# Two attention layers rebuilt on 64-key blocks with two heads on the partitions, the position table added by TensorE in every score unit

## The edit

- Keys come in 64-key blocks. Two heads share a matmul's partitions: head one on rows 0 to 63, head two on rows 64 to 127, of operands and of scores. A pair of heads takes 256+192+128+64 = 640 columns (before, 768 for two heads).
- A sequence's scores are five units of 1024 columns (two PSUM banks). In layer 0 units alternate between the two `psS`; in layer 1 `psS[0]` is for `rank` and `psS[1]` for scores.
- Layer 1: the maxima enter as three more rows of the score matmul's operand (48+3), written there by a DMA. TensorE adds the table in all units (`ADDED` is empty), three bf16 parts for the scores and two for `rank`, against the identity. VectorE takes maxima by one `tensor_reduce` a unit.
- q and k have three buffers, the values three; values come from PSUM straight into their padded place by ScalarE (before: GpSimd). Hardware loops over steps are unrolled; normalisation runs two steps ahead. Tables come ready from DRAM (before: turned by TensorE).

```diff
-SROWS = 96
+HROWS = 48
-QW = 384
+BLK = 64
+NB = T // BLK
+PAIRS = H // 2
+UNITS = 5
+QKB, VB = 3, 4
+PAIR_BLOCKS = ((0, 0), (1, T), (3, 2 * T - BLK))
+RANK_BLOCKS = ((3, 0), (2, T), (0, 2 * T - BLK))
+ADDED = ()
...
+            def clip(n, i):
+                dve.wait_ge(exp_done, UNITS * n + i + 1)
...
+                dve.scalar_tensor_tensor(out=to, in0=to, scalar=CLIP_LO, in1=top, op0=ALU.max, op1=ALU.min).then_inc(clipped, 1)
...
+            def maxima(m, i):
+                dve.wait_ge(ranked, UNITS * m + i + 1)
+                dve.tensor_reduce(out=granules[:, 16 * i:16 * (i + 1)], in_=psS[0][:].rearrange("p a (g c) -> p (a g) c", c=BLK),
+                                  axis=AX.X, op=ALU.max).then_inc(maxed, 1)
...
+            def score_unit(n, i, ps, rows, done):
...
+                for w, p, b, at in cells:
+                    width = T - BLK * b
+                    for h2 in range(2):
+                        r = BLK * h2
+                        last = pe.matmul(ps[r:r + BLK, w, at:at + width], kb[r:r + rows, p, BLK * b:BLK * (b + 1)],
+                                         qb[r:r + rows, p, BLK * b:T], start=(w not in begun), stop=True, skip_group_check=True)
...
+            def score1(n, i):
+                c = UNITS * n + i
+                if i == 0:
+                    pe.wait_ge(m_in, 32 * (n - B + 1))
...
+                    pe.wait_ge(exp_done, c)
...
+                score_unit(n, i, psS[1], HROWS + 3, None)
+                for k in range(3):
+                    if i < 4:
+                        for b, at in PAIR_BLOCKS:
+                            for w in range(2):
+                                last = pe.matmul(psS[1][:, w, at:at + T - BLK * b], ident16[:], key_parts[:, k, pair_of(i, w), 0:T - BLK * b],
+                                                 start=False, stop=True, skip_group_check=True)
...
+            def rank(m, i):
...
+                    pe.wait_ge(maxed, UNITS * m + i)
...
+                for k in range(2):
+                    if i < 4:
+                        for w, p, b, at in cells:
+                            width = BLK * (b + 1)
+                            last = pe.matmul(psS[0][:, w, at:at + width], ident16[:], query_parts[:, k, p, T - width:T], start=False,
+                                             stop=True, skip_group_check=True)
```

More of the change, by code:

```diff
@@ L222, in build, with steps, weighed_by, added_by @@
         block = ctx.enter_context(nc.Block())
[L224 to L230, removed]
+        def steps(body, base=0):
+            for s in range(base, base + NS):
+                body(s, s == base, s == base + NS - 1)
+        def weighed_by(n, i):
+            return 3 * n + (1, 1, 2, 2, 3)[i]
+        def added_by(n, i):
+            return len(ADDED) * (n - B) + sum(a <= i for a in ADDED)
+        def pair_of(i, w):
+            return i // 2 + 4 * (i % 2) + 2 * w
         def routes_now(s):
-            return isinstance(s, int) and s % NS == NS - 2
+            return s % NS == NS - 2
         def spread_over(t, pattern):
@@ L286, in spread @@
             def spread(step):
+                if step >= 2:
+                    for n in (2 * step - 4, 2 * step - 3):
+                        sp.wait_ge(qk_in[n % QKB], 192 * (n // QKB + 1))
+                at = step - NS * layer[0]
                 for n, (scr, w) in enumerate(((scr_q, "q"), (scr_k, "k"))):
@@ L300, in load @@
+            def load(n):
+                if n >= QKB:
+                    sp.wait_ge(scored, UNITS * (n - QKB + 1))
+                for j, (scr, to) in enumerate(((scr_q, qs), (scr_k, ks))):
                     row = 0
                     for group in GROUPS:
-                        which = group[n]
+                        which = group[j]
                         step_of_parts = P * T * (which[1] - which[0] if len(which) > 1 else 0)
                         rows = DK * len(which)
[L305 to L308, removed]
@@ L520, in gates @@
[L520 to L539 removed]
+            low(0)
@@ L649, in tokens @@
             def tokens(step, t):
[L651 removed]
+                return X[:, step % NS * ST + t, :]
             layer = [0]
@@ L676, in normalise @@
                 dve.wait_ge(newt, 4 * step + 4)
-                if not (isinstance(step, int) and step == 0):
+                if step:
                     dve.wait_ge(xn_kept, 16 * step)
+                    dve.wait_ge(xn_turned, step)
                 for t in range(ST):
@@ L930, in _ @@
             split(NS)
-            for q in range(4):
-                maxima(0, q)
+            stream(1)
+            moments_of(NS + 1)
+            normalise(NS + 1)
+            for i in range(UNITS):
+                maxima(0, i)
             negate(0)
@@ L1045, in add_out_0 @@
-            def add_out_0(at):
-                add_layer1(0, at)
-            def add_out_1(at):
-                add_layer1(1, at)
-            steps(dve, body1, NS)
-            finish(1, 2 * B - 1)
-            add_out_1(NS - 1)
+                n = 2 * s
+                for u in range(2):
+                    ranks = not (last and u)
+                    m = n + u + 1 - B
+                    if ranks:
+                        maxima(m, 0)
+                    add_bias(n + u, 0)
+                    if ranks:
+                        maxima(m, 1)
+                    add_bias(n + u, 1)
+                    if not (first and u == 0):
+                        if last and u == 0:
+                            slots1()
+                        finish(1 - u, n + u - 1)
+                        add_out(n + u - 1)
+                    if u and s + 2 < 2 * NS:
+                        stream(s + 2 - NS)
+                        moments_of(s + 2)
+                    if ranks:
+                        maxima(m, 2)
+                    add_bias(n + u, 2)
+                    if u == 0 and not last:
+                        split(s + 1)
+                    if u and s + 2 < 2 * NS:
+                        normalise(s + 2)
+                    if ranks:
+                        maxima(m, 3)
+                    add_bias(n + u, 3)
+                    if ranks:
+                        maxima(m, 4)
+                        negate(m)
+                    add_bias(n + u, 4)
+                    if u and routes_now(s):
+                        choose()
+                    if u and last:
+                        blocks_and_weights()
@@ L1056, in weights_of @@
+            steps(body1, NS)
+            finish(1, TOTAL - 1)
+            add_out(TOTAL - 1)
             def weights_of(s):
@@ L1156, in turn @@
                     act.wait_ge(v_ps, 2 * step)
-                    if layer[0] and not (isinstance(step, int) and step == NS):
+                    if step > NS:
                         act.wait_ge(xnT_kept, 16 * (step - NS))
@@ L1369, in values_read @@
                 pe.wait_ge(logits_out, n)
-            def score(s, u, q, first):
-                if q == 0:
-                    pe.wait_ge(qk_in[u], 96 * (s + 1))
-                rows = SROWS
-                for half in range(2):
-                    if not (first and u == 0 and q == 0):
-                        pe.wait_ge(exp_done, 16 * s + 8 * u + 2 * q + half - 1)
-                    for i in range(2):
-                        h = 4 * (2 * half + i) + q
-                        pe.matmul(psS[half][:, i, 0:P], ks[u][0:rows, h, P:T], qs[u][0:rows, h, P:T], start=True, stop=True)
-                        last = pe.matmul(psS[half][:, i, P:QW], ks[u][0:rows, h, 0:P], qs[u][0:rows, h, :], start=True, stop=True)
-                    last.then_inc(scored, 1)
@@ L1473, in body @@
+                if n:
+                    weigh(n - 1, 1)
+                score(n, 1)
+                if n:
+                    weigh(n - 1, 2)
+                score(n, 2)
+                values_read(n + 2)
+                if n:
+                    out_project(1, n - 1)
                 if not last:
-                    if not first:
-                        pe.wait_ge(x_done, 2 * s - 1)
+                    if n:
+                        pe.wait_ge(x_done, n - 1)
                     turn(s + 1)
-                score(s, 0, 3, first)
@@ L1625, in _ @@
             values1(NS)
-            pe.wait_ge(heads_masked, 4)
-            pe.wait_ge(key_lo, len(PE_PAIRS))
-            pe.wait_ge(qk_in[0], 96 * (NS + 1))
-            for q in range(4):
-                rank(0, 0, q, ("ranks", 0, q - 1) if q else ("layer 0", 0, 0))
+            for i in range(UNITS):
+                rank(0, i)
             turn_maxima(0)
             def body1(s, first, last):
-                n = 2 * (s - NS)
-                score1(s, 0, 0, ("ranks", n, 3))
-                if not first:
-                    out_project(1, 2 * s - 1)
-                score1(s, 0, 1, ("scores", n, 0))
-                weigh(s, 0, 0, False, (0,))
+                n = 2 * s
+                m = n - B
+                rank(m + 1, 0)
+                score1(n, 0)
```

(44 more changed lines are left out.)

1012 lines of the change are left out of this document (476 added, 536 removed).

## What the kernel has to compute

```python
# 16 sequences of T=256 tokens, width 128, 16 heads of width 8
xn = layernorm(x);  x = x + attn0(xn) + top1_ffn(xn)        # layer 0
xn = layernorm(x);  x = x + attn1(xn) + top2_ffn(xn)        # layer 1
# attn0
scores = clip(einsum('bhtd,bhsd->bhts', q, k) * 8**-0.5, -10, 10)
attn   = softmax(scores + causal_mask);  out = (attn @ v) @ Wout.T
# attn1: 38 offsets back (0..32, 48, 64, 96, 128, 192)
scores = q . k[n - offset] * 8**-0.5 + pos_bias[offset, head]   # -inf where n < offset
out    = (softmax(scores) @ v * sigmoid(x @ Wgate.T + bgate)) @ Wout.T + bout
```

## Where the time went without the edit

| | before |
|---|---|
| median of 3 runs | 1155.18 us (1154.0 to 1162.87) |
| profiled execution: its own time, its span | 1156.15 us, 1154.2 us |
| granted TensorE clock, mean | 0.887 |
| PE, PEld, DVE, ACT, POOL busy | 75%, 53%, 58%, 32%, 29% |
| instructions | 25310 |
| the chain that ended last, by engine | issue 40%, POOL 17%, PE 17%, DVE 11%, DMA 8% |

### Profiler output for the unedited kernel

How to read it: one execution, slowest core, us unless ns; L and a number is a source line. 1 busy time by engine, 2 the same in 40 slices (tenths; PEclk the granted TensorE clock), 3 DMA queues, 4 the chain that set the end, 5 groups by cost and what they waited for, 6 DMA issues and landing times.

```text
span 1154.2 us, 25310 instructions
## 1 busy us (share of the span) xinstructions
PE 866.6 (75%) x8874; PEld 614.4 (53%) x8874; DVE 667.9 (58%) x2325; ACT 368.6 (32%) x691; POOL 333.2 (29%) x357
## 2 busy tenths in 40 slices
PE   3877786776724478787878888886873899999990
PEld 2444454444514156565655665654651788887650
DVE  5676767768713368787878777878660122222342
ACT  2434444343401123333333333332330333333330
POOL 5221221212683211202030303031775000000775
PEclk9888879888867679998999899988996999999995
DMA  7644223442334402130312121231212566665332
GB/s 232 174 124 121 74 72 103 123 124 69 88 100 115 109 11 82 30 90 24 88 38 80 42 67 57 52 59 31 77 62 71 156 192 188 197 186 152 106 98 69
DMA packets 127647, 113.46 MB, mean 98 GB/s; under 512 B 10941, under 2 KB 111114, under 8 KB 124522
## 3 DMA queue, kind: packets, MB, share of 16 engines
q1 hardware_dynamic: 121322, 99.91, 30.6%
q0 software_dynamic: 6272, 12.86, 4.1%
HBM read 70.70 MB, written 37.83 MB: 94 GB/s over the span
## 4 chain that ended last, share of the span: by engine, by line
issue 40%; POOL 17%; PE 17%; DVE 11%; DMA 8%; SPq 5%; ACT 1%; POOLq 0%; DVEq 0%; ACTq 0%
POOL tables L643 5%; POOL x_slots L614 4%; DMA tables<-in_L_ffn_w 4%; PE psN L1738 4%; POOL x_slots L544 3%; PE psN L1401 2%; DVE psS L905 2%; PE psS L1728 2%; POOL rstd L485 1%; PE psS L1565 1%; SPq L396 1%; POOL k_parts L498 1%; DMA ks<-scr_k 1%; PE psA L1348 1%; DVE xn L680 1%
## 5 line engine op out<-in xcount | busy, mean ns | idle before, releaser
L1189 ACT ACTIVATE wide_all<-psS 128x768 f32<-128x768 f32 x128 | 96.9, 809 | 107.2 <-PE psS L1382 106.9
L1401 PE MATMUL psN<-wide_all,ones_pad 128*32 128x256 f32 (+1 forms) x2048 | 121.4, 360 | 0.0
L1401 PE MATMUL psN<-wide_all,vpad 128*32 128x256 f32 (+1 forms) x2048 | 119.5, 355 | 0.2
L643 POOL DMA_INDIRECT tables<-y_slots,slots_at x64 | 61.7, 963 | 198.4 <-DMA y_slots<-tables 179.2
L905 DVE CUSTOM_DVE_ANT_0 psS<-psS,tables 128x256 f32<-128x256 f32 x256 | 118.3, 462 | 0.0
L699 DVE SCALAR_TENSOR_TENSOR wide_all<-wide_all,diagcap 128x1024 f32<-128x1024 f32 x64 | 78.4, 1225 | 64.0 <-ACT wide_all L1189 63.9
L1562 PE MATMUL psS<-qs,ks 96*128 96x128 bf16 (+1 forms) x512 | 108.0, 257 | 8.7 <-DVE smax L905 7.3
L903 DVE CUSTOM_DVE_ANT_0 psS<-psS,tables 128x128 f32<-128x128 f32 x256 | 82.0, 320 | 55.7 <-issue 55.6
L1275 ACT ACTIVATE wide_all<-psS 128x384 f32<-128x384 f32 x128 | 61.3, 490 | 160.6 <-PE psS L1551 160.3
L1565 PE MATMUL psS<-tables,flip 128*128 128x128 bf16 (+1 forms) x768 | 105.7, 256 | 0.0
L1324 ACT ACTIVATE wide_all<-psS,tables 128x256 f32<-128x256 f32 x160 | 62.8, 474 | 127.7 <-PE psS L1728 77.1
(11 more groups left out here) (265 smaller groups left out, 1682.4 us busy)
## 6 DMA issues: line engine op xcount, KB each, us to landing
tables<-in_L_ffn_w SPq DMA_DIRECT2D x80, 256.0 KB, 3.0
scr_q<-q_parts SPq DMA_DIRECT2D x32, 192.0 KB, 2.3
scr_k<-k_parts SPq DMA_DIRECT2D x32, 192.0 KB, 2.3
qs<-scr_q SPq DMA_DIRECT2D x32, 192.0 KB
ks<-scr_k SPq DMA_DIRECT2D x32, 192.0 KB
x_slots<-ones_sq SPq DMA_DIRECT2D x8, 640.0 KB, 6.7
tables<-x_slots SPq DMA_DIRECT2D x40, 128.0 KB, 2.3
y_slots<-tables SPq DMA_DIRECT2D x40, 128.0 KB, 3.0
```

The lines of the kernel that those rows point to most:

```text
L643: pool.indirect_dma_start(picked[:, t, k, :], None, y_slots, bass.IndirectOffsetOnAxis(ap=slots_at[:, k, t:t + 1], axis=0))\
L1189: act.activation(probs[q][:, 2 * half:2 * half + 2, :], psS[half][:, :, 0:QW], ACT.Exp, scale=SCALE).then_inc(exp_done, 1)
L1401: last = pe.matmul(psN[u][VW * g:VW * (g + 1), at + to[0]:at + to[1]], w, probs[q][:, g, cols[0]:cols[1]], start=(q == 0 and part == 0 and ...
```

## Measured

Slower: a run takes 7.1% more time than it did.

| | before | after |
|---|---|---|
| median of four runs each | 1157.65 us | 1240.1 us (1238.68 to 1244.44) |
| ratio to before | | 1.0715, 95% interval 1.0661 to 1.0769 |
| span of the profiled execution | 1154.2 us | 1238.5 us |

A forecast was written before the change was run, and what follows sets the result against it. It took TensorE as layer 1's nearest bound (167 of 200 us busy, VectorE 156) and neither engine as full in layer 0. Sum: 1155 + 30 (layer 1) - 45 (layer 0) = 1140 us, between 1080 and 1215.

The forecast's parts named there:

- The first layer would lose 45 us: Layer 0: from about 17.3 to 14.5 us a sequence by a sixth fewer columns, three buffers and normalisation two steps ahead.
- The start and the two joints stay alike: Outside both attention layers: the start and the two joints take as long as before, so no term in the sum.
- In the second layer TensorE gains 2.5 us a sequence net: Layer 1: TensorE's work grows by 2.5 us net; 30.5 us a sequence for about 28.6, 30 us more in all.
- every piece of normalisation on VectorE holds it up: Layer 1: with one PSUM buffer each for ranks and scores, normalisation holds TensorE, helping cancel what freed VectorE gives back.
- The sums against the identity: Layer 1, TensorE: identity sums alone are 25600 columns a sequence, 11.0 us, against 27648 bf16 columns (11.9 us) before.
- full overlap: Layer 1, TensorE: the 64-row score tiles, 10240 columns a sequence, run in pairs and take 4.4 us.
- The way named as the strongest to the slower side: The two 64-row tiles do not overlap: another 4.4 us a sequence in layer 1, 2.2 in layer 0, near 1235 us.
- VectorE stops being a bound: Layer 1: VectorE loses 16.8 us a sequence of table sums and maxima, gets five reductions of about 6.2 us.

## Review

### Why the prediction was wrong

The forecast was 1140 us, 2% faster than before; the change measured 1240.1 us beside 1157.65, slower by 7%. The main cause is the order of the work and the queues in the rebuilt kernel, not the amount of work: with every sum kept and only order and queues changed (output projections a unit later in both layers, normalisation behind the third maxima, the experts' slots a step earlier, the first ranks in two buffers, large writes issued late, the first layer's loads of k issued by GpSimd) it took 1145.3 us, 0.991 of the kernel before (0.988 to 0.9945). That is 95 us, more than the whole loss of 82. Two steps of the prediction failed: of the 100 us by which it missed, 36 lie in the first and about 65 in the second of the four steps below.

1. *The first layer would lose 45 us, since neither engine is full and a sixth of the columns goes.* This step failed. Between the second and the last sequence's heads the first layer lost 9 us. Fewer columns were not less work: over that stretch TensorE's busy time fell from 178.5 to 171.7 us and VectorE's from 170.7 to 169.0. For the scores alone, an estimate from rows: five units of 0.56 us are 2.8 us a sequence, where 6144 columns at 0.43 ns were 2.6, since the 64-row tiles overlap only in part. Nor did the quarter of the time in which the engines were idle turn out to be room: TensorE waited as long as before (57 us) for the heads, which VectorE makes behind two clips, and for q and k, which go through project, split, store and twelve load issues of 0.65 us, six more than before. Putting the output projections later alone gave 7 us in the whole kernel, halving SyncE's load issues alone gave none, and both together gave 16. That fits two paths of nearly one length, but most of the 16 us came with a higher granted clock (0.89 for 0.85, TensorE busy 12.5 us less) and only about 5 from shorter waits. Even with both, the stretch lost 25 us and not 39; what holds the rest is open.

2. *The start and the two joints stay alike.* This step failed too, and it is the larger part of the miss: by the times of the heads the start lost 10 + 16 us, the entry of the second layer 21, the joint ahead of it 3 and the end 14. The start: two 1.28 MB writes, made so that the tables need no turning, sat in SyncE's queue ahead of the small loads, each of which then took up to 6 us to issue; moving writes, fills and late weights behind the first steps' loads gave 20 us. The entry: five rank units in one PSUM buffer in a row; alternating two buffers gave 11 us, the other 10 are open. The end: the slots of the experts were worked out a step later than before, and the 64 scatters ended 39 us behind the last heads and not 25; putting them back gave 17 us.

3. *In the second layer TensorE gains 2.5 us a sequence net, every piece of normalisation on VectorE holds it up, and the layer gets 30 us longer.* The sum came out, 28.7 us from the first to the last heads, but in part by luck. TensorE's gain was mis-sized: over eight sequences it was busy 23.7 us a sequence before and 27.6 after, 4.0 more. The sums against the identity took 12 us a sequence and not 11, and a unit's tiles 0.56 us and not the 0.44 of full overlap. Yet that is not what made the layer longer. With order and queues mended and the same sums it took 418.7 us, 2 more than before, so 26 of the 29 us were order: VectorE's queue held TensorE up, as the prediction said of the normalisation, but its price was set only as what cancels VectorE's gain. The way named as the strongest to the slower side, no overlap of the tiles at about 1235 us (its own terms give 1246), is not what happened, though its time is close: one after another the tiles would take 0.88 us.

   How dear the sums are depends on the order. In the changed kernel, leaving out the scores' sums, 114 us of matmuls, gave back only 21: TensorE waited longer for VectorE's queue (maxima, heads with their reciprocal of 1.75 us, normalisation) and the granted clock fell from 0.97 to 0.84. With the order partly mended (output projections a unit later, normalisation behind the maxima, 23 us gained by itself) leaving the same sums out gave 45. With all changes of order, leaving out one of the two parts of the query table gave 27 us of its 38 (1145.3 to 1118.6), where it had given 17 in the old order. Giving two of five units back to VectorE cost 40 us in the changed kernel and 37 in the partly mended one.

4. *VectorE stops being a bound.* By its work, yes: its maxima took 6.1 us a sequence (forecast 6.2, though its own 1.1 ns a column gives 5.6), and its busy share in the second layer fell from 78% to 44%. But it stayed on the path through the order of its queue. A queue that is half empty still held up TensorE here, since what TensorE needed next stood behind 3 to 5 us of other work.

On the packing of tiles, the Trainium skill (TensorE: Matmul & The Clock Gate, Part 3: Packing small matmuls — row/col tiling) says that matmuls at different tile positions run at once in the array. The trace agrees in part, with 0.56 us for twelve where one after another they would take 0.88.

Open: the single gains (23 + 17 + 17 + 11 + 20 + 16 us = 104) fall 18 us short of the 122 us that all of them gave together, 1118.6 us, 0.968 of the kernel before; which pairs account for the rest was not tried. Nor was a layout with more than one PSUM buffer each for ranks and scores in the steady part of the second layer. The kernel before never got such changes of order itself, so what the new layout is worth against a reordered kernel before is not shown; and every run kept the unrolled loops and the new buffers, so their part is not shown either.

### What to carry to other kernels

When a rebuild takes work off an engine, read the gain from the waits of the engine that is left, and ask what stands ahead of the awaited piece in the other engine's queue: order was worth 95 us here, and the new layout with its order mended took 0.991 of the kernel before, 10 us less. A part that gains from two fixes only when both are made may have two paths of one length, so try them together before dropping either, and look at the granted clock before you put the gain down to the waits. Look at the joints of a rebuilt kernel by one mark for each piece of work (here the writes of the heads), before and after; busy shares do not show them.

### What the runs showed of the hardware that was not expected

- Issuing a DMA is not of constant cost for SyncE: about 0.65 us for a load of q or k, 0.4 to 0.5 us for a weight, and 4.5 to 6.3 us for the same weight behind two writes of 1.28 MB. The Trainium skill (DMA: Bandwidth & Descriptors, Rules for kernel authors) advises one transfer in place of two to disjoint halves of the partitions, since both share the same DMA engines. Here the split into halves also doubled the issues of SyncE, from 6 to 12 for each sequence; no run merged them.
- Waits of 1.9 to 4.6 us on TensorE were followed by a few us at a granted clock of 0.50 to 0.55 (rank units of 1.00 + 1.89 us and not 0.63 + 1.06), the lower of its two levels of 1.2 and 2.4 GHz. Filling the wait of 1.9 us with idle matmuls kept the lines behind it at full speed and left the time as it was (1238.7 us beside 1240.1); behind the filler TensorE still waited 0.2 us for the heads.
- In the changed order, taking matmuls away from TensorE lowered the granted clock of the second layer: 0.97 with all table sums, 0.84 without those of the scores, 0.85 with VectorE making two of five. With the order partly mended, and shorter waits for the heads, it was 0.93 without those of the scores.
- VectorE's reciprocal of 128x256 took 1.75 us where other operations of that shape took 0.42.
